# A two-layer attention block: the copy of the accumulator two exponentials later, and seven tiles in a ring instead of eight

### What does this kernel compute?

```python
def _mha(x, kv, Wq, Wk, Wv, mask, causal):
    m = mask[:, None]
    Q = jnp.einsum('bsd,hdk->bhsk', x, Wq) * m
    K = jnp.einsum('bsd,hdk->bhsk', kv, Wk) * m
    V = jnp.einsum('bsd,hdk->bhsk', kv, Wv) * m
    energy = jnp.einsum('bhsk,bhtk->bhst', Q, K)
    ...
    score = jax.nn.softmax(energy / jnp.sqrt(jnp.asarray(dk, energy.dtype)), axis=-1)
    out = jnp.einsum('bhst,bhtk->bhsk', score, V) * m
    ...
z = _mha(x, x, Wq1, Wk1, Wv1, mask0, causal=True)
x1 = _layernorm(x + z, ln1_g, ln1_b)
z = _mha(x1, context, Wq2, Wk2, Wv2, mask1, causal=False)
x2 = _layernorm(x1 + z, ln2_g, ln2_b)
z = jnp.maximum(x2 @ fc1_w.T + fc1_b, 0.0) * mask0
z = (z @ fc2_w.T + fc2_b) * mask0
x3 = _layernorm(x2 + z, ln3_g, ln3_b)
# last layer
scores = jnp.einsum('brd,bfd->brf', x3, context)
out = x3 + jnp.einsum('brf,bfd->brd', jax.nn.softmax(scores, axis=-1), context)
```

### What was edited?

In both attentions ScalarE copies the accumulator of the head before two exponentials later: before exponential 7 instead of 5 in the causal one, before exponential 10 instead of 8 in the other. In `norm_project` the ring of row tiles has seven buffers instead of eight.

```diff
@@ attend, scalar engine
             for n in range(HEADS):
                 for k in range(NE):
-                    if k == half_end[0] and n:
+                    if k == half_end[0] + 2 and n:
                         copy_acc(n - 1)
                     exps(n, k)
             copy_acc(HEADS - 1)
@@ norm_project
         s = Space(nc, ctx, stage)
-        R, RZ = 8, 4
+        R, RZ = 7, 4
         STEPS = 12
         BLOCKS = 2 * STEPS
```

### Where does the old version spend its time?

The page is one execution under the profiler, slowest core; times in us unless marked ns, Lnnn a source line. Parts: engine busy times, 40 slices in busy tenths (PEclk is TensorE's granted clock), DMA queues, the critical chain, the costliest instruction groups (busy, mean ns, idle before and its releaser), DMA issues. The chain is left out here.

```text
span 2997.7 us, 53380 instructions
## 1 busy us (share of the span) xinstructions
PE 2733.3 (91%) x20496; PEld 1986.9 (66%) x20496; DVE 1825.7 (61%) x3098; ACT 1311.4 (44%) x2497; POOL 1525.4 (51%) x1420
## 2 busy tenths in 40 slices
PE   7999799999982899979999999999986989699999
PEld 6888577777761677755555555555544777578777
DVE  5433577777754655427777777777737887443443
ACT  1112366666652333315666666666652333122222
POOL 0000488888875344306888888888873443000000
PEclk9999799999995899988999999999996999899999
DMA  6653444444437799732323232323214331412211
GB/s 240 218 205 141 121 124 129 122 125 130 127 84 170 190 213 231 193 124 69 87 73 86 73 86 73 86 73 85 74 37 141 97 98 42 153 41 99 99 36 36
DMA packets 215197, 346.98 MB, mean 116 GB/s; under 512 B 37760, under 2 KB 122368, under 8 KB 214944
## 3 DMA queue, kind: packets, MB, share of 16 engines
q1 hardware_dynamic: 214944, 343.56, 39.1%
HBM read 215.48 MB, written 126.89 MB: 114 GB/s over the span
## 5 line engine op out<-in xcount | busy, mean ns | idle before, releaser
L768 DVE TENSOR_REDUCE cross_shift<-cross_mx 128x1 f32<-128x1024 f32 x512 | 590.4, 1210 | 129.4 <-PE cross_mx L567 129.4
L698 ACT ACTIVATE cross_weights<-cross_et 128x512 f32<-128x512 f32 x1024 | 536.8, 600 | 216.1 <-PE cross_et L584 209.2
L737 POOL TENSOR_TENSOR cross_chain<-cross_chain,cross_weights 128x1024 f32<-128x1024 f32 x192 | 456.5, 2416 | 0.0
L764 DVE CUSTOM_DVE_ANT_0 self_mx<-self_mx,self_tri 128x128 f32<-128x128 f32 (+7 forms) x512 | 374.9, 777 | 70.1 <-PE self_mx L567 64.8
L567 PE MATMUL cross_mx<-cross_k_stack,cross_q_stack 97*128 97x512 f32 x1024 | 366.7, 441 | 21.5 <-DMA cross_k_stack<-len_mask 19.7
L737 POOL TENSOR_TENSOR cross_chain<-cross_weights 128x1024 f32<-128x1024 f32 x128 | 312.4, 2441 | 135.0 <-ACT cross_weights L698 135.0
L698 ACT ACTIVATE self_weights<-self_et 128x512 f32<-128x512 f32 x576 | 302.3, 603 | 178.9 <-PE self_et L584 176.3
L584 PE MATMUL cross_et<-cross_q_stack,cross_k_stack 99*128 99x512 f32 x1024 | 331.5, 404 | 1.0 <-ACT cross_weights L698 0.9
L727 POOL TENSOR_TENSOR self_pair<-self_weights 128x896 f32<-128x896 f32 (+3 forms) x256 | 329.2, 1309 | 0.0
L567 PEld LDWEIGHTS cross_mx<-cross_k_stack,cross_q_stack 97*128 97x128 f32 x1024 | 161.7, 192 | 137.4 <-DVE cross_shift L768 67.7
L601 PE MATMUL cross_acc<-cross_weights,cross_v 128*32 128x256 f32 x4096 | 250.6, 386 | 0.0
(11 more groups left out here) (240 smaller groups left out, 4846.2 us busy)
## 6 DMA issues: line engine op xcount, KB each, us to landing
self_k_stack<-k_split SPq DMA_DIRECT2D x192, 128.0 KB
self_q_stack<-q_split SPq DMA_DIRECT2D x192, 128.0 KB
cross_k_stack<-k_split SPq DMA_DIRECT2D x192, 128.0 KB
cross_q_stack<-q_split SPq DMA_DIRECT2D x192, 128.0 KB
proj_raw<-in_xt SPq DMA_DIRECT2D x16, 1024.0 KB, 8.4
v_heads<-proj_v_batch SPq DMA_DIRECT2D x8, 2048.0 KB, 8.5
q_split<-proj_stage0hi SPq DMA_DIRECT2D x16, 512.0 KB, 3.7
q_split<-proj_stage0lo SPq DMA_DIRECT2D x16, 512.0 KB, 4.7
```

The costliest lines, as they stand in the source:

```text
L698: act.activation(pt[n % 2][buffer][:, at:at + width], et[m % E_BANKS][:, 0:width], ACT.Exp, scale=SCALE)\
L737: pool.tensor_tensor(chain[n % 2][c][:, :], so_far[:, :], pt[n % 2][i][:, :], ALU.add).then_inc(sum_done, 1)
L764: dve.tensor_tensor_reduce(out=scores(n, j, 0, end), in0=scores(n, j, 0, end), in1=tri_sb[:, S - end:S], scale=-1.0, scalar=3e38, op0=ALU.add,
L768: dve.tensor_reduce(out, scores(n, j, 0, S), AX.X, ALU.max, negate=True).then_inc(mx_read, 1)
```

### How fast was the old version?

| | |
|---|---|
| time, median of 3 runs | 2999.41 us (2993.08 to 3000.54) |
| profiled execution: its time, its span | 2999.41 us, 2997.7 us |
| mean granted TensorE clock | 0.946 |
| PE (TensorE matmul) busy | 2733.3 us, 91% |
| DVE (VectorE) busy | 1825.7 us, 61% |
| POOL (GpSimd) busy | 1525.4 us, 51% |
| ACT (ScalarE) busy | 1311.4 us, 44% |
| copies of the accumulator, self and cross | 64 of 599 ns, 64 of 598 ns |

### Did it help?

The edit cost 0.51% of the run time.

The kernel after takes 3012.86 us (median of 14 runs, 3000.91 to 3020.06) against 2999.97 us before (14 runs): ratio 1.0051, 95% interval 1.0039 to 1.0063. It is slower by 0.5%. Ratios and their intervals are taken over all fast runs and not from the two medians, so they can differ from the medians' quotient by up to 0.001; the one slow run (5323.57 us, in the experiment with the self attention's copy and the ring of seven) is left out of them and of the medians.

The account below looks back on a forecast made before the run. The prediction had the cross attention set the end, with TensorE little idle and ScalarE gapless in a head's second half. 2999.4 + 19 us, less some stalls, gave 3016 us; range 2996 to 3030.

Parts of the forecast that it names:

- The free place before: Cross attention, copy at 1804.31: ScalarE has waited 1.90 us for it and has no other work, so it is free.
- The bank chain: Cross attention, second half of a head: each score block needs the exponential three back; values begin 0.3 to 0.4 us later.
- The size of a head's loss: Cross attention: 0.3 us for each of 63 heads, 19 us in all; at 0.4, 25 us.
- stalls: Sum of the forecast: some stalls that the maxima would have caused are taken off 2999.4 + 19 us.
- how late score block 13 comes: Cross attention: exponential 10 ends at 1807.4, not 1806.80; block 13 starts near 1807.6 instead of 1807.06.
- 0.54 us for each exponential: Cross attention, second half of a head: ScalarE works without a gap, eight exponentials in 4.30 us.
- What the maxima gave back: Cross attention: a little of block 13's delay returns, as TensorE waits for the maxima anyway; 0.3 to 0.4 us remains.
- The self attention: Self attention: at most 0.1 us to win, copy ending about 708.4, just ahead of the values at 708.48; counted 0.
- The ring of seven: Norm stage: only the first batch's eighth tile waits for a store; key weights asked for earlier; 0 to 3 us, once.

### Why was the prediction right, and which term was too large?

**The main cause.** The whole change took 1.0051 of the time before (1.0039 to 1.0063), 3012.86 us against 2999.97. Moving the cross attention's copy alone took 1.0044 (1.0032 to 1.0055), and in both kernels a head of the cross attention takes 13.86 us instead of 13.67. The copy of the accumulator (all values of a head, gathered by TensorE in one bank of PSUM) left a moment in which ScalarE had been waiting 1.90 us for it, with no other work ready, and went between exponentials 9 and 10 of the same head, where three PSUM banks tie TensorE to ScalarE: score block k writes the bank that exponential k - 3 has just read. Exponential 10 came later, block 13 with it, and TensorE, busy for nearly all of the head, made up only a part of it before the values, and nothing behind them. 63 heads x 0.19 us = 12 us; the medians differ by 12.9 us. By the ratio the change cost 15 us (12 to 19), so a few microseconds more may lie outside this cause; no run shows where.

**The free place before.** The prediction said that the copy cost nothing where it was. Right: with it there, ScalarE idled 1.90 us ahead of it and 0.27 us behind it, and exponential 8 waited for its score block, not for the copy.

**The bank chain.** The prediction traced the loss through exponential 10, block 13, exponential 12, block 15 and the start of the values. Right: block 13's weight load waited 0.52 us for ScalarE and the pair of blocks 12 and 13 took 0.97 us instead of 0.62; block 15's weight load waited 0.21 us for ScalarE, and the values came 0.21 us later. Two runs make this more than an argument. With an additional copy of the same size ahead of exponential 10, and the accumulator copied as early as ever, the kernel took 1.0039 (1.0022 to 1.0055) and a head 13.87 us. With the copy ahead of exponential 13, behind the last exponential that a block of the same half needs, it took 0.9994 (0.9980 to 1.0009) and a head 13.67 us.

**The size of a head's loss was put too high.** The prediction's sum had 0.3 to 0.4 us a head, 19 to 25 us in all, and the forecast was 3016 us, 17 us over its starting time; the trace shows 0.19 us a head, and the medians differ by 12.9 us. (The forecast took 2 us off the sum for stalls, a size that no row gave.) The term at fault is how late score block 13 comes. The prediction had it 0.54 us late: the copy's full duration of 0.60 us, less 0.06 us of slack between exponential 10 and the block. In the trace the pair of blocks 12 and 13 ends 0.35 us late. Exponentials 10 to 13, before and after, the first maxima tiles being at 1804.20 and 1794.89:

```profile
1806.15 1.09 ACT L698 ACTIVATE cross_weights<-cross_et 128x512 f32<-128x512 f32 x2
1807.26 1.08 ACT L698 ACTIVATE cross_weights<-cross_et 128x512 f32<-128x512 f32 x2
```

```profile
1797.32 1.11 ACT L698 ACTIVATE cross_weights<-cross_et 128x512 f32<-128x512 f32 x2
1798.28 1.14 ACT L698 ACTIVATE cross_weights<-cross_et 128x512 f32<-128x512 f32 x2
```

Exponential 10 starts 2.43 us behind the first maxima tile instead of 1.95, so the copy pushed it back by 0.48 us and not by 0.60: it starts at 1797.32, while the copy, from 1796.85 and 0.60 us long, has not ended. And 0.13 us of that, not 0.06, was slack ahead of the end of block 13.

The Trainium skill, "ScalarE: Activation LUTs", section "What ACT_TABLE_LOAD costs", has an ACTIVATE of N elements with immediate scale and bias at 186 ns + 0.833 N ns, which gives an estimate of 612 ns for 512 elements, and says that those back to back overlap by about 93 ns. The trace agrees on the first (597 to 605 ns) and has a little more of the second (0.60 - 0.48 = 0.12 us).

The prediction also took 0.54 us for each exponential, as eight of them took 4.30 us. That mean mixes two paces. Before the change exponentials 8 to 11 started at 1805.18, 1805.67, 1806.15 and 1806.62, that is 0.47 to 0.49 us apart, ScalarE's own pace here. Exponentials 12 and 14 started 0.64 and 0.63 us behind the one ahead of each, at 1807.26 and 1808.39, as their score blocks ended only at 1807.23 and 1808.35. So nothing ahead of exponential 10 could absorb the copy, while behind it ScalarE caught up a little: exponential 12 comes 0.33 us late (3.39 us instead of 3.06), not 0.48.

**What the maxima gave back.** The prediction let the 0.54 us of block 13 shrink to 0.3 to 0.4 us at the values, because TensorE waits for the maxima there anyway. Right in kind and about in size: the 0.35 us shrank to 0.25 at the last maxima tile and 0.15 at block 14, and the wait of block 15 for exponential 12 made it 0.21 us. Over 680 us of the cross stage the waits for exponentials rose from 22.0 to 57.0 us and those for the maxima fell from 47.6 to 31.2 us.

**The self attention.** The prediction counted 0: at most 0.1 us to be won, and a copy that ends just ahead of the values that need it. Right: a head takes 8.62 us with either place. In the kernel after, where the copy stands before exponential 7 instead of 5:

```profile
704.18 1.08 ACT L698 ACTIVATE self_weights<-self_et 128x512 f32<-128x512 f32 x2 [1.60 <-PE self_et L584]
...
705.15 0.60 ACT L704 ACTIVATE self_acc_sb<-self_acc 128x512 f32<-128x512 f32 x1
...
705.63 1.11 ACT L698 ACTIVATE self_weights<-self_et 128x512 f32<-128x512 f32 x2
705.96 1.29 PE L601 MATMUL self_acc<-self_weights,self_v 128*32 128x256 f32 x26
```

The copy ends at 705.75, 0.21 us ahead of the values at 705.96. Behind it stand only exponentials 7 and 8, which no block of the same head waits for: a head has nine blocks, and block 8 needs exponential 5. So a move by the same number of exponentials is free in one attention and costs 0.19 us a head in the other.

**The ring of seven.** The prediction had the load of the first batch's eighth row tile wait for a store, the key weights asked for earlier, and 0 to 3 us for it, once. The load does wait, but mainly for something else: in the kernel after, 4.5 us until TensorE had turned (transposed) the first row tile, whose buffer it takes, and then 0.9 us for that tile's store. In two more kernels with seven tiles it waited 4.6 us for the turning and not for the store. Its issue moved from 25.5 us behind the last copy of the self attention (917.83 - 892.3) to 33.7 us (924.25 - 890.6), and the key weights' load from 33.6 to 25.7 us. The ring of seven alone took 1.0003 (0.9988 to 1.0018) of the time before, between 4 us less and 5 us more. That agrees with 0 to 3 us, but does not confirm it.

### What carries over to other kernels?

Before work is moved on an engine that is mostly idle (43% busy here), look at which of its neighbours another engine waits for through a short ring of buffers: with a ring of three, anything ahead of step k can hold up step k + 3 of the producer. The free places in this kernel were where the engine waits for the very thing that the moved work needs, and behind the last step that the producer still needs in that phase; ahead of exponential 10, between the two, 0.48 us of work cost 0.19 us a head. In the late place the copy still ended 0.17 us before the values that wait for it; how much later it could go was not tried. Price such work from start to start of back-to-back instructions, not by its duration, and look at the single steps before using their mean: some are the engine's own pace and some that of the engine that feeds it.

### What did the runs show of the hardware beyond what was expected?

Two copies or exponentials of 128x512 numbers from PSUM on ScalarE that have their inputs ready start 0.47 to 0.49 us apart though each lasts 0.60 us.

The norm stage took between 438.0 and 451.7 us in the seven profiled executions, and already 438.0 to 449.9 us with the ring of eight (on two chips): one execution's stage says nothing of a change of a few microseconds there. Within it, the queue waits for the key mask that it has just stored 75.7 to 89.5 us in total; the shortest wait goes with the shortest stage and the longest with the longest, but whether this makes the spread was not tried.
